# Scores with keys on the partitions, in blocks of 256 queries, for an attention layer in split fp32

### Which function is being tuned?

```python
def attention(x, ctx):                    # x: 2048 x 256 (layer-normed), ctx: 1601 x 256
    q, k, v = x @ Wq.T + bq, ctx @ Wk.T + bk, ctx @ Wv.T + bv
    attn = softmax(q @ k.T / sqrt(256))
    return (x + attn @ v) @ Wo.T + bo

def ffn(x):                               # 8 experts, the best 2 of each row, rank 64
    top, idx = top_k(x @ Wg.T + bg, 2)
    h = gelu(einsum('nd,erd->enr', x, W1))
    out = 2.0 * einsum('enr,edr->ned', h, W2)
    return sum of softmax(top) * out at idx

x = x + tanh(g_xattn) * attention(layernorm(x), ctx_1024)
x = x + tanh(g_ffn) * ffn(layernorm(x))
```

### What does the change do?

A block is now 256 queries, and a score tile has 128 keys on the partitions and 256 queries in the columns, so that the exponentials are already the left operand of the attention matmuls. Key tiles come in pairs (512 columns, one bank). ScalarE copies the scores with the bias into one buffer, `scores_of`. VectorE takes a running maximum over the pairs; TensorE transposes it, VectorE reduces it, TensorE spreads it back, and VectorE subtracts it from the scores. ScalarE takes the exponential twice (once into fp32r, once into fp32), and GpSimd subtracts the two. The row sum is a column of ones in `VO`. All loops are unrolled. Buffers and banks are dealt out anew, and the first block's work stands in the setup, between the products for `VO`. The expert layer keeps its work.

TensorE, the attention loop:

```diff
-            with pe.Fori(2, TILES - 3, 2) as t:
-                for h in range(2):
-                    scores(t + (h + 1), 1 - h)
-                    attend(t + h, h)
+            def scores(b):
+                pe.wait_ge(s_xnT_hi, b + 1)
+                pe.wait_ge(s_xnT_lo, b + 1)
+                for g in range(PAIRS):
+                    i = b * PAIRS + g
+                    if i >= 3:
+                        pe.wait_ge(s_kept, i - 2)
+                    _, tiles, k = pair(g)
+                    for j in range(tiles):
+                        k0 = (2 * g + j) * P
+                        for dc in range(DC):
+                            mm = three(score_bank(b, g)[0:k, j * QB:(j + 1) * QB],
+                                       KQ_hi[:, dc, k0:k0 + k], KQ_lo[:, dc, k0:k0 + k],
+                                       xnT_hi[:, b % 2, dc, :], xnT_lo[:, b % 2, dc, :], dc == 0, dc == DC - 1)
+                    mm.then_inc(s_score, 1)
+            for b in range(1, BLOCKS):
+                scores(b)
+                weigh(b - 1, 0, range(0, 4))
+                turn_max(b)
+                weigh(b - 1, 0, range(4, 9))
+                spread_max(b)
+                weigh(b - 1, 0, range(9, KT))
+                if b + 1 < BLOCKS:
+                    transpose_xn(b + 1)
+                    project(b)
+                    weigh(b - 1, 1, range(KT))
```

TensorE, the setup around the first block (18 uses of three banks in turn):

```diff
-            for g in range(4):
-                pe.wait_ge(s_kq_lo, 5 + g)
-                for n in GROUPS[g]:
-                    pe.wait_ge(s_kbcol, n + 1)
-                    k, at = key_rows(n), (n % 4) * P
-                    mm = pe.transpose(S[g][:, at:at + k], kb_col[0:k, n:n + 1].to_broadcast([k, P]), ident[0:k, 0:k])
-                mm.then_inc(s_kb_mm, 1)
...
+                if n in AFTER:
+                    turn_weights(AFTER.index(n))
+                if n == 3:
+                    turn_max(0)
+                if n == 5:
+                    spread_max(0)
+                if n == 10:
+                    transpose_xn(1)
+            project(0)
```

ScalarE:

```diff
+            def keep_scores(b):
+                if b == 0:
+                    act.wait_ge(s_kb, 2)
+                    act.wait_ge(s_kbcol, KT)
+                for g in range(PAIRS):
+                    _, tiles, k = pair(g)
+                    act.wait_ge(s_score, b * PAIRS + g + 1)
+                    if b >= 1:
+                        act.wait_ge(s_plo, (b - 1) * PAIRS + g + 1)
+                    for j in range(tiles):
+                        n = 2 * g + j
+                        ins = act.activation(scores_of[0:k, n, :], score_bank(b, g)[0:k, j * QB:(j + 1) * QB],
+                                             ACT.Identity, bias=key_bias[0:k, n:n + 1])
+                    ins.then_inc(s_kept, 1)
+            def exponentials(b, g):
+                tiles, n, k = pair(g)
+                act.wait_ge(s_sub, b * PAIRS + g + 1)
+                if b >= 2 and g == 0:
+                    act.wait_ge(s_attn, 2 * (b - 1))
+                act.activation(pT_hi[0:k, b % 2, tiles, :], scores_of[0:k, tiles, :], ACT.Exp, scale=SCALE)
+                act.activation(scores_of[0:k, tiles, :], scores_of[0:k, tiles, :], ACT.Exp, scale=SCALE
+                               ).then_inc(s_exp, 1)
+            keep_scores(0)
...
             for n in range(KT):
...
+                vo_high(n)
+                if n in AFTER:
+                    weight_high(AFTER.index(n))
+                if n == 7:
+                    normalize_x(1)
+                if n >= 6:
+                    exponentials(0, n - 6)
+                if n == 11:
+                    xnT_high(1)
...
+            for b in range(1, BLOCKS):
+                keep_scores(b)
+                if b + 1 < BLOCKS:
+                    normalize_x(b + 1)
+                else:
+                    normalize_z(0, 0)
+                    normalize_z(1, 1)
+                for g in range(PAIRS):
+                    exponentials(b, g)
+                    if g == 2:
+                        xnT_high(b + 1) if b + 1 < BLOCKS else zT_high(0, 0)
```

GpSimd and VectorE:

```diff
+            def pT_low(b, g):
+                tiles, n, k = pair(g)
+                pool.wait_ge(s_exp, b * PAIRS + g + 1)
+                pool.tensor_tensor(pT_lo[0:k, b % 2, tiles, :], scores_of[0:k, tiles, :],
+                                  f32(pT_hi[0:k, b % 2, tiles, :]), ALU.subtract).then_inc(s_plo, 1)
...
+            def less_max(b, g):
+                tiles, n, k = pair(g)
+                dve.wait_ge(s_spread, b + 1)
+                dve.tensor_tensor(scores_of[0:k, tiles, :], scores_of[0:k, tiles, :],
+                                  M[0:k, 0:QB].unsqueeze(1).to_broadcast([k, n, QB]), ALU.subtract
+                                  ).then_inc(s_sub, 1)
...
+            for b in range(1, BLOCKS):
+                if b >= 2:
+                    attention_out(2 * (b - 2) + 1)
+                if b + 1 < BLOCKS:
+                    x_statistics(b + 1)
+                maximum(b)
+                row_maximum(b)
+                for g in range(4):
+                    less_max(b, g)
+                xnT_low(b + 1) if b + 1 < BLOCKS else zT_low(0, 0)
+                for g in range(4, PAIRS):
+                    less_max(b, g)
+                attention_out(2 * (b - 1))
+                residual(b)
```

More of the change, by code:

```diff
@@ L45, in flamingo_layer @@
     KT = FULL + 1
+    PAIRS = (KT + 1) // 2
     KPAD = KEYS + KEYS % 2
+    VW = D + 2
     CH = 402
     CHUNKS = [(c * CH, min(CH, KPAD - c * CH)) for c in range(4)]
-    GROUPS = [range(g * 4, min(g * 4 + 4, KT)) for g in range(4)]
-    HALF = 2 * CH
     ER = E * R
@@ L55, in flamingo_layer @@
     WARM_UP = 7
+    AFTER = (2, 3, 5, 6, 8)
+    TURNS = KT + len(AFTER)
     assert D == 2 * P and REST > 0 and CHUNKS[-1][0] + CHUNKS[-1][1] == KPAD and ER == 512
-    assert TILES % 2 == 0 and TILES >= 8
+    assert TILES == 16 and KT == 13
     with ExitStack() as ctx:
@@ L170, in flamingo_layer @@
         expert_gate = sb("expert_gate", [P, 2, E])
[L173 to L176, removed]
+        S = [bank(f"S{c}") for c in range(3)]
+        M = bank("M")
+        T = bank("T")
+        J = bank("J")
+        A = [bank(f"A{c}") for c in range(2)]
+        KB = (*S, M)
+        FT = (J, A[1])
         ld = {n: sem("ld_" + n) for n in ("wkq", "bq", "bk", "ctx0", "ctx1", "ctx2", "wo", "wv", "bvo", "gates",
@@ L230, in f32 @@
             return ap.bitcast(F32)
-        def count(eng, value):
-            return value if isinstance(value, int) else eng.compute_val(value)
         def tile_of(t):
[L239 to L246, removed]
+            return X[:, t * D:(t + 1) * D]
         def key_rows(n):
@@ L259, in ctxT_part, with vo_turn, weight_turn, turn_bank @@
                     ctx_bank(g)[:].rearrange("p (a k) -> p a k", a=2)[:, :, 0:n])
[L261 to L267, removed]
+        def vo_turn(n):
+            return n + sum(a < n for a in AFTER)
+        def weight_turn(j):
+            return AFTER[j] + 1 + j
+        def turn_bank(i):
+            return (A[0], A[1], J)[i % 3]
+        def weight_part(j, w1T, w2T):
+            src = turn_bank(weight_turn(j))
+            if j < 2:
+                return w1T[:, j, :, 0:ER // 2], src[:].rearrange("p (b n) -> p b n", b=2)
+            if j < 4:
+                b = j - 2
+                return w2T[:, 2 * b:2 * b + 2, :].rearrange("p a d -> p (a d)"), src[:]
+            return (w1T[:, :, :, ER // 2:UPW],
+                    src[:, 0:DC * E].rearrange("p (a b n) -> p a b n", a=DC, b=2))
+        def pair(g):
+            return (slice(2 * g, 2 * g + 2), 2, P) if 2 * g + 1 < KT else (slice(2 * g, 2 * g + 1), 1, REST)
+        def score_bank(b, g):
+            return S[(b * PAIRS + g) % 3]
         def gated_half(t, h):
@@ L288, in row @@
             return v.rearrange("(a d) -> a d", a=1)
+        last = TILES - 1
         @block.sync
@@ L340, in _, with x_moments @@
             pool.memset(ones_row[:], 1.0).then_inc(s_const, 1)
+            pool.memset(f32(VO_hi[:, :, D:D + 1]), 1.0).then_inc(s_ones, 1)
+            pool.memset(f32(VO_hi[:, :, D + 1:VW]), 0.0).then_inc(s_ones, 1)
+            pool.memset(f32(VO_lo[:, :, D:VW]), 0.0).then_inc(s_ones, 1)
             pool.wait_ge(s_const, E + 5)
[L343 to L357, removed]
+            def x_moments(b):
+                pool.wait_ge(s_xmv, 2 * (b + 1))
+                if b >= 1:
+                    pool.wait_ge(s_xn, 2 * b)
+                pool.tensor_scalar(x_ve[:], x_mv[:, :, 1], EPS, None, ALU.add).then_inc(s_xve, 1)
+                pool.wait_ge(s_xve, b + 1)
+                pool.tensor_tensor(x_rstd[:], x_ve[:], minus_half[:, 0:2], ALU.pow).then_inc(s_xpow, 1)
+                pool.wait_ge(s_xpow, b + 1)
+                for h in range(2):
+                    pool.tensor_scalar(x_shift[:, h:h + 1], x_mv[:, h, 0:1], x_rstd[:, h:h + 1], -1.0,
+                                       ALU.mult, ALU.mult).then_inc(s_xsh, 1)
```

(243 more changed lines are left out.)

596 lines of the change are left out of this document (202 added, 394 removed).

### Where does the old version spend its time?

How to read it: one execution, slowest core, us unless ns; L and a number is a source line. 1 busy time by engine, 2 the same in 40 slices (tenths; PEclk the granted TensorE clock), 3 DMA queues, 4 the chain that set the end, 5 groups by cost and what they waited for, 6 DMA issues and landing times.

```text
span 281.3 us, 6413 instructions
## 1 busy us (share of the span) xinstructions
PE 275.7 (98%) x2061; PEld 269.9 (96%) x2061; DVE 185.9 (66%) x667; ACT 134.9 (48%) x304; POOL 51.9 (18%) x120
## 2 busy tenths in 40 slices
PE   6999999999999999999999999999999999999995
PEld 6998999999999999999999999999999999999994
DVE  0788587494584864946748558476475677777774
ACT  1666286344434534445335343453347565555540
POOL 1021076110101101101011010110050242222221
PEclk9999999999999999999999999999999999999999
DMA  7980000000000000000000000000000000000012
GB/s 197 370 265 3 0 2 1 2 1 3 0 0 2 0 0 0 0 0 0 0 0 0 0 0 0 0 1 0 0 0 2 0 3 37 37 37 37 37 38 77
DMA packets 7215, 8.14 MB, mean 29 GB/s; under 512 B 3670, under 2 KB 5536, under 8 KB 6944
## 3 DMA queue, kind: packets, MB, share of 16 engines
q1 hardware_dynamic: 6656, 7.95, 8.4%
q10 hardware_dynamic: 544, 0.00, 0.1%
HBM read 5.85 MB, written 2.10 MB: 28 GB/s over the span
## 4 chain that ended last, share of the span: by engine, by line
PE 97%; DMA 2%; issue 0%; DVE 0%; ACT 0%; SPq 0%
PE A L434 13%; PE A L436 13%; PE A L435 13%; PE S L434 12%; PE S L436 12%; PE S L435 12%; PE T L558 8%; PE T L703 2%; DMA ctx_nat<-in_ctx 2%; PE S L448 1%; PE B L682 1%; PE B L519 1%; PE T L464 1%; PE T L436 1%; PE T L435 1%; PE T L434 1%
## 5 line engine op out<-in xcount | busy, mean ns | idle before, releaser
L866 ACT ACTIVATE pT_hi<-T 128x512 fp32r<-128x512 f32 x64 | 33.1, 517 | 78.6 <-PE T L558 78.6
L434 PE MATMUL A<-VO_hi,pT_hi 128*128 128x256 f32 (+1 forms) x208 | 59.9, 288 | 0.0
L435 PE MATMUL A<-VO_lo,pT_hi 128*128 128x256 f32 (+1 forms) x208 | 58.5, 281 | 0.0
L436 PE MATMUL A<-VO_hi,pT_lo 128*128 128x256 f32 (+1 forms) x208 | 58.5, 281 | 0.0
L434 PE MATMUL S<-KQ_hi,xnT_hi 128*128 128x402 f32 (+1 forms) x128 | 47.9, 374 | 0.0
L436 PE MATMUL S<-KQ_hi,xnT_lo 128*128 128x402 f32 (+1 forms) x128 | 44.1, 345 | 0.0
L435 PE MATMUL S<-KQ_lo,xnT_hi 128*128 128x402 f32 (+1 forms) x128 | 44.0, 344 | 0.0
L1090 DVE TENSOR_TENSOR pT_lo<-T,pT_hi 128x512 fp32r<-128x512 f32 x64 | 37.2, 581 | 6.0 <-ACT pT_hi L866 5.0
L1074 DVE CUSTOM_DVE_ANT_0 probs<-S,key_bias 128x402 f32<-128x402 f32 x64 | 36.5, 570 | 4.2 <-PE S L436 3.0
L435 PEld LDWEIGHTS A<-VO_lo,pT_hi 128*128 128x128 f32 (+1 forms) x208 | 39.3, 189 | 0.0
L436 PEld LDWEIGHTS A<-VO_hi,pT_lo 128*128 128x128 f32 (+1 forms) x208 | 39.2, 189 | 0.0
(11 more groups left out here) (187 smaller groups left out, 597.0 us busy)
## 6 DMA issues: line engine op xcount, KB each, us to landing
X<-in_x SPq DMA_DIRECT2D x2, 1024.0 KB, 9.1
out<-X SPq DMA_DIRECT2D x7, 256.0 KB, 2.0
ctx_nat<-in_ctx SPq DMA_DIRECT2D x2, 512.0 KB, 5.9
ctx_nat<-in_ctx SPq DMA_DIRECT2D x2, 256.0 KB, 3.9
w<-in_L_ffn_W SPq DMA_DIRECT2D x1, 512.0 KB, 11.8
w<-in_L_ffn_W SPq DMA_DIRECT2D x2, 256.0 KB, 10.7
wk<-in_L_xattn_Wk SPq DMA_DIRECT2D x1, 256.0 KB, 4.8
wq<-in_L_xattn_Wq SPq DMA_DIRECT2D x1, 256.0 KB, 5.1
```

Of the source, the lines that this page charges most:

```text
L434: pe.matmul(dst, lhs_hi, rhs_hi, start=first, stop=False)
L435: pe.matmul(dst, lhs_hi, rhs_lo, start=False, stop=False)
L436: return pe.matmul(dst, lhs_lo, rhs_hi, start=False, stop=last)
L866: act.activation(dst, src, ACT.Copy).then_inc(s_pT_hi, 1)
```

### What were the times without the change?

| | |
|---|---|
| measured time, median of 3 | 282.7 us |
| span of the profiled execution | 281.3 us |
| TensorE busy | 275.7 us, 98% of the span |
| VectorE busy | 185.9 us, 66% |
| ScalarE busy | 134.9 us, 48% |
| GpSimd busy | 51.9 us, 18% |
| TensorE's share of the chain that ended last | 97% |
| granted TensorE clock | 1.000 |

### What did the forecast say?

The prediction took TensorE to bound the kernel: 282.7 us, less about 18 saved on TensorE, plus 2 for stalls in the attention loop and 5 for idle time in the setup, about 271 us, range 263 to 279.

### What happened to the run time?

Slower: a run takes 1.2% more time than it did.

The kernel became slower: 286.5 us (285.64 to 286.91) against 283.0 us, a ratio of 1.0123 with a 95% interval of 1.0103 to 1.0143. The forecast was 271 us.

A forecast was written before the change was run, and what follows sets the result against it.

The forecast's parts named there:

- TensorE is the bound, and the change saves it about 2 us per 256 queries: Attention loop: every other engine waits for TensorE; counting its instructions, it gains 2.0 us per block, 16 us in all.
- 2 us for stalls in the whole attention loop: Attention loop: allowance of 2 us in all, as the single score buffer ties ScalarE, GpSimd and TensorE together.
- About 5 us of idle time in the setup, for ScalarE's exponentials: Setup: first block's exponentials between value-row splits, 1.7 us per key tile against TensorE's 0.7, idle TensorE about 5 us.
- 1.4 us for the transposes of the key bias: TensorE's 13 transposes of the key bias: claimed as a saving of 1.4 us, within the total of about 18.
- The strongest way to the other side, the loop of ScalarE and GpSimd through one score buffer: Attention loop: taking turns adds 3 us per block, block about 24 us, kernel about 290; chance of slower overall 0.09.

### Why was the prediction wrong: the work saved was real, two waits ate it?

The main cause: the change moved work from TensorE into chains that run through VectorE, and two waits in them cost 9.2 us together, more than the 5.6 us that the change gains without them. With the small product that waits for the gates' tanh moved behind the first running maximum the kernel took 282.4 us; with the transposes of the maximum three key tiles later in each block 280.9 us; with both 277.3 us, where the changed kernel took 286.5 and the kernel before 283.0 us.

- *TensorE is the bound, and the change saves it about 2 us per 256 queries.* Right, as far as its own instructions go. Matmuls came 0.12 us apart, and with the gap closed a block took 20.9 us, where 20.7 were counted and two tiles before took 22.7.
- *2 us for stalls in the whole attention loop.* This step failed. In every block TensorE came to the transposes of the maximum 0.64 us too early, because two copies and three maxima, 2.6 us, follow the scores of the last full pair of key tiles, and only 2.0 us of TensorE's work stood in between. A block took 21.6 us; putting the transposes three key tiles later, which adds no work and removes none, gave 5.6 us back.
- *About 5 us of idle time in the setup, for ScalarE's exponentials.* This step failed most, in size and in cause. (Its own prices, 1.7 us on ScalarE against 0.7 on TensorE for each of the seven key tiles that carry exponentials, make 7 us, not 5.) From the first block's scores to the second's TensorE's own instructions, 168 matmuls and 26 transposes, come to about 22.9 us; the stretch took 36.6 us, a loss of 13.7. The largest single wait was none of ScalarE's exponentials: VectorE took its instructions in the order given, and a 0.15 us product, which nothing needed yet, held six maxima back for 9.4 us, until ScalarE had done all copies and then the tanh. TensorE lost 4.0 us at one place by it. Moving the product gave back 4.1 us of the time.
- *What is left of the setup.* With both waits gone the stretch is still 32.6 us, 4.7 more than the 22.9 and 5 that were forecast. Giving the expert weights banks of their own (278.3 us) and taking the first block's exponentials after all splits (276.9 us) changed nothing that can be measured: each time a wait of 2.0 or 2.3 us appeared at the next place. The price of the step's own mechanism shows in the second of these: with the exponentials out of their way the splits of the value rows ended 3 us sooner, and the copies of the second block's scores, waiting for the same exponentials, took it back. Which part sets this rest is open. The two edits were not tried together, and no run took away VectorE's waits for ScalarE's part of the expert weights, 5.8 us with both waits gone.
- *1.4 us for the transposes of the key bias.* They are gone, but the first scores start at 27.8 us, where they started at 27.9 us before. TensorE waited 0.5 us for the normalised queries, and the products ahead had begun 0.6 us later; in the other runs' profiles the scores start at 26.4 to 27.9 us. The saving is of the size of that scatter, which goes with TensorE's pace in the first 11 us, and so it is not shown.
- *The strongest way to the other side, the loop of ScalarE and GpSimd through one score buffer.* It ended on that side, but not that way. The subtractions on GpSimd took 1.30 us and the exponentials 0.62 us, near the 1.3 and 0.66 counted, and with the transposes later no wait for either showed in the steady blocks. The Trainium skill, page "GPSIMD Engine Reference", section 3.1, gives an fp32 add of two tensors on GpSimd about twice VectorE's time; the trace agrees, with 1.30 us for a subtraction on GpSimd against 0.69 us for a maximum of the same size on VectorE.

In sum: 8.7 us more in the setup than forecast, 3.9 us more in the six blocks than allowed, 0.7 us in the last block and 1.4 us of key bias that did not show make 14.7 of the 15.5 us between 271 and 286.5. Another 0.7 us is rounding: the forecast's terms add up to 271.7, not 271.

### What carries over to other kernels?

Before counting what a bound engine saves, follow the new chain from its last instruction to the one that needs the answer, with every engine's order in hand, and put as much of that engine's own work in between: here 2.0 us stood against a chain of 2.6 us, in every block. In a setup, look at what stands in front of the long instructions in each queue; a wait for something that is not needed yet blocks all that stands behind it. And when a wait is removed and the time does not fall, look for the wait that took its place before blaming the next suspect.

### What did the runs show of the hardware?

- After the gap of 4.0 us TensorE's granted clock was at half (0.50, the 1.2 GHz level, from 42 to 48 us), and matmuls of 256 columns came 0.21 us apart instead of 0.12, for 5.2 us. Filled with 34 matmuls that nobody reads, the same place ran at 0.12 us, but the kernel gained only 0.5 us, within the intervals. The Trainium skill, page "TensorE: Matmul & The Clock Gate", section "HAM oscillation — how this bites in real kernels", puts the penalty at the throttled time times one half; by that rule the 5.2 us would have cost an estimated 2.6 us. Here the measurement decides: half clock cost little, since other engines set the pace. Two more profiles agree: with the product with the gates moved alone TensorE was at full clock through the whole setup, with both moves at half from 51.2 to 54.6 us, and the stretch from the first scores to the second took 32.6 us in both.
- In the run with separate banks for the weights TensorE was at half clock from about 52 to 62 us, and the stretch from the first scores to the second, which ended at 60.45 us, was the same 32.6 us as without. But the last 1.5 us of half clock fell on the second block's scores, where TensorE waits for nobody, and there they cost: that block took 21.7 us instead of 21.0. The slices of that run (engines' busy us, granted clock, DMA share, GB/s):

```profile
50.00:55.00 5.00, 3.48 (x16) 2.89 (x16) 3.05 (x9) 4.22 (x11) 3.04 (x4) 0.67 0.00 2
55.00:60.00 5.00, 4.01 (x17) 3.62 (x18) 2.82 (x7) 5.00 (x12) 5.00 (x6) 0.50 0.00 0
```

- TensorE's pace in the first 11 us differed from profile to profile, and with it the start of all that follows. The eight products of the two weight matrices `wq` and `wk` took 3.4 us in the profile of the changed kernel (granted clock 0.50 from 8 to 10 us) and 1.9 us with the product with the gates moved (1.00), and the first scores started at 27.8 and 26.6 us. The record can miss it: in the profile before it says 1.00, yet the first eight transposes, from 5.8 us, took 1.94 us there, and 1.06 us with the product moved.
